# VectorE statistics and normalised tiles in halves, a step apart, in a two-layer transformer kernel

## What was changed

A norm's statistics become two events of two tiles each (`stat`), with a step between them, and so do its normalised tiles (`xn`). Two projections of a half get a step between them. In layer 1 the statistics are taken out of the residual sum of the projection and done by the same two events. At the end of the kernel, where the chain is laid out without steps, the order is: both projections, both halves of the statistics, then the last norm's tiles (`fin`).

```diff
     return [x for j in many for x in job(kind, u, j)]
 
 
+def statistics(u, k, th):
+
+    return [(0, [("stat", u, k, th, 0)]), GAP, (0, [("stat", u, k, th, 1), ("stats", u, k, th)])]
+
+
 def norm(u, k, th):
 
-    return [(0, [("stats", u, k, th)]), GAP, (0, [("xn", u, k, th), ("bias_in", u, k, th)]), GAP,
+    return [*statistics(u, k, th), GAP, (0, [("xn", u, k, th, 0)]), GAP, (0, [("xn", u, k, th, 1), ("bias_in", u, k, th)]), GAP,
             *job("lnT", u, k, th, 0), *job("lnT", u, k, th, 1), GAP]
 
 
 def front(u, th):
 
-    steps = [*job("proj", u, 2 * th), *job("proj", u, 2 * th + 1)]
+    steps = [*job("proj", u, 2 * th), GAP, *job("proj", u, 2 * th + 1), GAP]
     if u < B:
         return steps + norm(u, 1, th)
-    return steps + [GAP, (0, [("stats", u, 1, th)]), GAP, *[(0, [("fin", u, t)]) for t in (4 * th, 4 * th + 1)], GAP,
+    return steps + [*statistics(u, 1, th), GAP, *[(0, [("fin", u, t)]) for t in (4 * th, 4 * th + 1)], GAP,
                     *[(0, [("fin", u, t)]) for t in (4 * th + 2, 4 * th + 3)]]
 
 
...
         return [("mstore", *e[1:]) for e in max_rows(step)] + [("mput", *e[1:]) for e in max_rows(step - 2)]
 
 
-    plan += [("warm", 0), ("stats", 0, 0, 0), ("silu",), ("stats", 0, 0, 1), ("xn", 0, 0, 0)]
+    plan += [("warm", 0), ("stat", 0, 0, 0, 0), ("stat", 0, 0, 0, 1), ("stats", 0, 0, 0), ("silu",)]
+    plan += [("stat", 0, 0, 1, 0), ("stat", 0, 0, 1, 1), ("stats", 0, 0, 1), ("xn", 0, 0, 0, 0), ("xn", 0, 0, 0, 1)]
     add("mod", 0)
     for cc in range(CC):
         add("lnT", 0, 0, 0, cc)
-    plan.append(("xn", 0, 0, 1))
+    plan += [("xn", 0, 0, 1, 0), ("xn", 0, 0, 1, 1)]
     add("qk", 0, 4)
     add("qk", 0, 0)
     for cc in range(CC):
...
             def lnT(e):
                 _, u, k, th, cc, _ = e
                 bank_ = wait_bank(pe, e[:-1])
-                pe.wait_ge(xn_done, 4 * counts[("xn", u, k, th)])
+                pe.wait_ge(xn_done, 2 * counts[("xn", u, k, th, 1)])
                 for t in range(4):
                     mm = pe.transpose(bank_[:, t * P:(t + 1) * P], xn[:, t, cc * P:(cc + 1) * P], idf[:, :])
                 mm.then_inc(job_full, 1)
...
                         link(dve.tensor_scalar(l1c[:, 2 + cc, :], modc[:, 8 + cc, :], b_, None, ALU.mult))
                     dve.tensor_tensor(l1c[:, 2:4, :], l1c[:, 2:4, :], modc[:, 10:12, :], ALU.add).then_inc(modulation_done, 1)
 
-            def stats(e):
-                _, u, k, th = e
+            def stat_(e):
+                _, u, k, th, half = e
                 b = u % B
-                if k == 1 and u >= B:
-
-                    return
                 if k == 0 and u < B:
                     dve.wait_ge(x_in[b][th], 16)
-                for t in range(4 * th, 4 * th + 4):
+                tiles = (4 * th + 2 * half, 4 * th + 2 * half + 1)
+                for t in tiles:
                     i = dve.bn_stats(stat[:, t, :], xs[:, b * TT + t, :])
                 link(i)
-                for t in range(4 * th, 4 * th + 4):
+                for t in tiles:
                     i = dve.bn_aggr(mv[:, t, :], stat[:, t, :])
-                i.then_inc(stats_done, 1)
-                dve.wait_ge(stats_done, counts[e])
+                if half == 0:
+                    link(i)
+                else:
+                    i.then_inc(stats_done, 1)
+                    dve.wait_ge(stats_done, counts[("stats", u, k, th)])
 
             def xn_(e):
-                _, u, k, th = e
-                dve.wait_ge(rstd_done, counts[("stats", u, k, th)])
-                n = counts[e]
-                if n > 1:
-                    prev = [p for p in plan[:plan.index(e)] if p[0] == "lnT"][-1][:-1]
-                    dve.wait_ge(job_full, jobs[prev][0] + 1)
-                if th == 0 and (before := sum(p[0] == "fin" for p in plan[:plan.index(e)])):
-
-                    for k4 in range(4):
-                        dve.wait_ge(out_stored[k4], 16 * before // 4)
-                for t in range(4):
+                _, u, k, th, half = e
+                if half == 0:
+                    dve.wait_ge(rstd_done, counts[("stats", u, k, th)])
+                    if counts[e] > 1:
+                        prev = [p for p in plan[:plan.index(e)] if p[0] == "lnT"][-1][:-1]
+                        dve.wait_ge(job_full, jobs[prev][0] + 1)
+                    if th == 0 and (before := sum(p[0] == "fin" for p in plan[:plan.index(e)])):
+
+                        for k4 in range(4):
+                            dve.wait_ge(out_stored[k4], 16 * before // 4)
+                for t in (2 * half, 2 * half + 1):
                     tt = 4 * th + t
                     dve.tensor_scalar(xn[:, t, :], xs[:, (u % B) * TT + tt, :], mv[:, tt, 0:1], rstd[:, 1, tt:tt + 1],
                                       ALU.subtract, ALU.mult).then_inc(xn_done, 1)
...
                 else:
                     dve.tensor_tensor(xt, bank_, xt, ALU.add).then_inc(job_dve, 1)
                     dve.wait_ge(job_dve, jobs[e][2])
-                    for t in range(t0, t0 + many):
-                        i = dve.bn_stats(stat[:, t, :], xs[:, (u % B) * TT + t, :])
-                    link(i)
-                    for t in range(t0, t0 + many):
-                        i = dve.bn_aggr(mv[:, t, :], stat[:, t, :])
-                    if half_done:
-
-                        n = counts[("stats", u, 1, t0 // 4)]
-                        i.then_inc(stats_done, 1)
-                        dve.wait_ge(stats_done, n)
 
             def gelu(e):
 
...
                                          op0=ALU.mult, op1=ALU.add).then_inc(fin_x, 1)
 
             first = dict(silu=silu, mask=mask_)
-            does = dict(mod=mod, stats=stats, xn=xn_, sm=sm, neg=neg, mrow=mrow_, orec=orec, fin=fin, gelu=gelu)
+            does = dict(mod=mod, stat=stat_, xn=xn_, sm=sm, neg=neg, mrow=mrow_, orec=orec, fin=fin, gelu=gelu)
             for e in plan:
                 if is_job(e) and not is_last(e):
                     continue
...
 
                 readers = [p for p in plan[:plan.index(e)] if p[0] == "fin" and p[2] // 4 == th or p[0] == "xn" and p[3] == th]
                 if readers and readers[-1][0] == "xn":
-                    pool.wait_ge(xn_done, 4 * counts[readers[-1]])
+                    pool.wait_ge(xn_done, 2 * counts[readers[-1]])
                 elif readers:
                     pool.wait_ge(fin_x, counts[readers[-1]])
                 link(pool.tensor_scalar(rstd[:, 0, ts], mv[:, ts, 1], EPS[u // B], 1.0, ALU.add, ALU.mult))
...
             def bias_in(e):
 
                 _, u, k, th = e
-                pool.wait_ge(xn_done, 4 * counts[("xn", u, k, th)])
+                pool.wait_ge(xn_done, 2 * counts[("xn", u, k, th, 1)])
                 if u == 0 and k == 0:
                     pool.wait_ge(rows_done, 1)
                 bias = gbias[:, u % B, k, :] if u < B else row[:, ROWS_KEPT.index("proj1"), :]
...
             for e in plan:
                 if is_job(e) and not is_last(e):
                     continue
-                if e == ("xn", 0, 0, 1):
+                if e == ("xn", 0, 0, 1, 1):
                     pool.wait_ge(xn_done, 8)
                     quarter(0, 0)
                     ones(0)
```

## What the kernel has to compute

```python
# layer 0
mod = silu(c) @ ada_w.T + ada_b
shift_msa, scale_msa, gate_msa, shift_mlp, scale_mlp, gate_mlp = split(mod, 6)
h = layernorm(x) * (1 + scale_msa) + shift_msa
x = x + gate_msa * (softmax(mask(q @ k.T / 4)) @ v @ proj_w.T + proj_b)
h = layernorm(x) * (1 + scale_mlp) + shift_mlp
x = x + gate_mlp * (gelu(h @ fc1_w.T + fc1_b) @ fc2_w.T + fc2_b)
# layer 1 (sln: gamma * (layernorm(h) * ln_g + ln_b) + beta)
h = sln(x)
h1 = x + (softmax(q @ k.T) / 16) @ v @ Wp.T + bp
out = sln(h1) + h1
```

## Baseline

| what | before |
|---|---|
| time, median of 3 runs | 1067.98 us (1064.85 to 1069.47) |
| profiled execution: time / span | 1072.13 us / 1070.1 us |
| TensorE busy (matmul) | 944.3 us, 88% |
| VectorE busy | 781.6 us, 73% |
| ScalarE busy | 665.3 us, 62% |
| GpSimd busy | 260.9 us, 24% |
| chain that ended last, by engine | PE 60%, ACT 11%, DVE 9%, issue 7%, SPq 6% |
| mean granted TensorE clock | 0.944 |

### Its profile

The page is one execution under the profiler, slowest core; times in us unless marked ns, Lnnn a source line. Parts: engine busy times, 40 slices in busy tenths (PEclk is TensorE's granted clock), DMA queues, the critical chain, the costliest instruction groups (busy, mean ns, idle before and its releaser), DMA issues.

```text
span 1070.1 us, 16414 instructions
## 1 busy us (share of the span) xinstructions
PE 944.3 (88%) x5256; PEld 414.3 (39%) x5256; DVE 781.6 (73%) x1429; ACT 665.3 (62%) x1290; POOL 260.9 (24%) x348
## 2 busy tenths in 40 slices
PE   7598779998999889998999999999898899988982
PEld 5353323333444344443444434444433333333321
DVE  5497667798667787667776677867787989999722
ACT  1015455676776657666677756666676668768790
POOL 6145422202221423123222233312221200010011
PEclk8888799998999999999999989999999979989996
DMA  5890084312211621003520235000044422111011
GB/s 184 228 236 25 1 264 101 74 30 57 57 27 37 138 59 28 8 25 82 116 44 20 54 69 131 10 24 22 27 115 88 80 53 56 28 47 33 16 39 31
DMA packets 53574, 73.95 MB, mean 69 GB/s; under 512 B 23101, under 2 KB 30655, under 8 KB 52047
## 3 DMA queue, kind: packets, MB, share of 16 engines
q1 hardware_dynamic: 46398, 69.47, 27.0%
q10 hardware_dynamic: 7092, 3.43, 1.2%
HBM read 40.33 MB, written 28.07 MB: 64 GB/s over the span
## 4 chain that ended last, share of the span: by engine, by line
PE 60%; ACT 11%; DVE 9%; issue 7%; SPq 6%; DMA 3%; POOL 2%; ACTq 1%; POOLq 0%; DVEq 0%
PE acc L803 16%; PE single L773 11%; PE single L787 10%; ACT prob L938 8%; PE single L828 6%; PE single L841 6%; PE single L745 4%; SPq L577 4%; DVE mx L1087 4%; PE single L757 3%; PE single L815 2%; ACT gi L962 2%; PE single L735 1%; DMA qs<-max_rows 1%; ACT ge L963 1%
## 5 line engine op out<-in xcount | busy, mean ns | idle before, releaser
L1087 DVE TENSOR_REDUCE mx<-single 128x1 f32<-128x512 f32 x1024 | 646.0, 684 | 205.7 <-PE single L773 196.6
L938 ACT ACTIVATE prob<-single 128x512 f32<-128x512 f32 x1024 | 539.0, 614 | 208.3 <-PE single L787 207.8
L787 PE MATMUL single<-qs,ks 51*128 51x512 f32 x1024 | 252.6, 492 | 35.3 <-DVE mx L1087 23.7
L803 PE MATMUL acc<-prob,va 128*17 128x512 f32 x2048 | 278.1, 616 | 3.1 <-ACT oraw L949 1.8
L773 PE MATMUL single<-ks,qs 49*128 49x512 f32 x1024 | 228.0, 444 | 50.5 <-ACT prob L938 35.5
L787 PEld LDWEIGHTS single<-qs,ks 51*128 51x128 f32 x1024 | 99.5, 190 | 326.8 <-ACT prob L938 126.1
L773 PEld LDWEIGHTS single<-ks,qs 49*128 49x128 f32 x1024 | 102.4, 196 | 118.6 <-ACT prob L938 76.2
L745 PE MATMUL single<-hT,wqkv 128*128 128x512 f32 x128 | 68.0, 666 | 3.3 <-ACT hT L885 3.3
L1318 POOL TENSOR_SCALAR gi<-gi 128x512 f32<-128x512 f32 x32 | 19.8, 618 | 201.1 <-ACT ge L963 201.1
L803 PEld LDWEIGHTS acc<-prob,va 128*17 128x17 f32 x2048 | 34.3, 96 | 84.9 <-issue 56.1
L828 PE MATMUL single<-hT,wfc 128*128 128x256 f32 x256 | 63.8, 392 | 0.0
(11 more groups left out here) (80 smaller groups left out, 562.4 us busy)
## 6 DMA issues: line engine op xcount, KB each, us to landing
q_rows<-parts SPq DMA_DIRECT2D x93, 128.0 KB, 2.4
qs<-q_rows SPq DMA_DIRECT2D x62, 192.0 KB
k_rows<-parts SPq DMA_DIRECT2D x90, 128.0 KB, 2.4
ks<-k_rows SPq DMA_DIRECT2D x30, 384.0 KB
oT<-oraw SPq DMA_DIRECT2D x128, 32.0 KB, 2.0
osum<-sum_rows SPq DMA_DIRECT2D x32, 128.0 KB
xs<-in_x SPq DMA_DIRECT2D x4, 512.0 KB, 8.0
rec<-oraw SPq DMA_DIRECT2D x128, 2.0 KB, 1.7
```

The source lines that it names most:

```text
L787: mm = pe.matmul(to[t], ks[g][rows, h, s * P:(s + 1) * P], qs[g][rows, h, :], start=True, stop=True)
L803: mm = pe.matmul(acc[h * CW:h * CW + VW, :], va[u % 2][:, s, i % GROUPS * HG + h, :], prob[:, (n - 1) % DEEP, k, :], start=(s == 0), stop= ...
L938: act.activation(prob[:, step % DEEP, h * TILES + t, :], banks(e)[t], ACT.Exp).then_inc(exp_done, 1)
L1087: dve.tensor_reduce(mx[:, item(u, i) % 2, t, h * TQ + qt, kh:kh + 1], banks(e)[t], AX.X, ALU.max).then_inc(mx_out, 1)
```

## Forecast, written ahead of the run

TensorE, busy 88% of the span, was taken to set the pace. Shorter waits of about 14 us, counted as 10 after new ScalarE waits, stood against 1.0 us lost at the end; forecast 1059.5 us, range 1050 to 1068.

## Timing with the edit

The kernel needs nearly the same time, 0.48% less.

The changed kernel takes 1063.88 us (median of 15 runs, 1056.89 to 1071.17), the kernel before in the same comparison 1069.47 us (15 runs, 1064.16 to 1072.72). The ratio is 0.9952, 95% interval 0.9931 to 0.9972: 5.1 us faster, between 3.0 and 7.4.

A forecast was written before the change was run, and what follows sets the result against it.

The forecast's parts named there:

- the likeliest outcome: Whole kernel: faster by over 0.5%, chance 0.57; within 0.5% had 0.30, slower 0.13.
- eight waits of 1.93 us behind residuals: Norms behind residual sums: TensorE's waits shrink 1.2 us at each of four second-MLP residuals, 1.9 us at each of four projections.
- waits for ScalarE: TensorE meets ScalarE later, so some gain turns into these waits: about 14 us of gain counted as 10.
- the first norms: Two norms without a residual and the early 6.7 us wait for a normalised tile: may give 2 us together.
- The end: Last norm: the first half's statistics now stand behind the last residual, moving the kernel's end out by 1.0 us.
- The way to the other side: Layer 1's later query and key stores and loads miss first maxima of units 2 and 3: 7 us each, 1073 us.

## Afterwards

### Why the prediction was right in size and wrong in its main term

The forecast was 8.5 us faster (1059.5 us, range 1050 to 1068); 5.1 us were measured (1063.88 us; 5.6 us by the medians), inside the range and on the forecast side. The reason given for it was wrong, so that the time fell inside the range is luck: the largest term gave nothing in time, and the gain came from a place that had been priced at a part of 2 us. Whether the likeliest outcome came true, faster by over 0.5%, is not settled: it is 0.48% by the ratio, with an interval from 0.28 to 0.69%. The terms of the forecast add up to 9.0 us; it stands at 8.5.

**The main cause.** The gain comes from the two first norms of unit 1 (the second batch element in layer 0), near the start of the attention stream. With the change in these two norms alone the kernel took 1062.28 us against 1067.93 (0.9948); with the change everywhere but there it took 1068.65 (1.0005). In these norms it is not the halving that pays, but that the norm takes two steps longer: with two empty steps there and nothing halved anywhere, which gives every engine but VectorE the order that the halves in these norms give it, the kernel took 1059.53 us against 1069.31 (0.9907). The two steps do two things. TensorE has more to do while GpSimd, late with the biases of unit 0 (5.51 us of them in front of the 1/sqrt), holds VectorE and so the transposes; the wait there went from 6.7 to 4.0 us (to 1.6 us with two empty steps). And unit 1's stores of query and key parts fall behind two other transfers on SyncE's queue, which issues in the list's order: the weights, and the load of the row maxima that the third item (steps 16 to 23) needs. So that load is issued at 134.91 us in place of 153.43 and a wait of 5.60 us is gone. With only these two norms halved and, on that queue alone, the load put behind twelve of those stores again, the wait came back (5.5 us) and the kernel took 1066.14 us against 1069.31: of the 5.7 us, 3.2 were left. One empty step left the load behind twelve stores and the weights, and it gained nothing (1.0023).

**The term that failed: eight waits of 1.93 us behind residuals.** Eight norms stand behind a residual sum, and their burst of statistics holds up maxima that TensorE waits for. The forecast took the four waits behind a second-MLP residual down by 1.2 us each and the four behind a projection to nothing, 12.4 us, less 4 us that would turn into waits for ScalarE. In the trace before, all eight waits are there, at 1.93 or 1.94 us. Behind the second-MLP residuals they hardly shrank (8.1 us together before, 7.6 us after): in the norm shown above one wait became three of 1.08, 0.72 and 0.37 us, since the second half of the statistics and the first two tiles hold maxima up as well. Behind the projections they fell from 7.7 to 4.0 us. And in time even this came to nothing. With the change everywhere but in the two first norms, TensorE's waits for maxima over this stretch (steps 32 to 192) fell by 6.0 us, but those for the load of row maxima rose by 7.4 us, the stretch took 649.1 us against 648.6, and the kernel was level with the one before. ScalarE did not take the gain, contrary to the forecast; the waits for it fell from 23.5 to 21.0 us.

**The term that was mis-sized: the first norms.** The forecast gave 2 us for the two norms without a residual and the early wait of 6.7 us together. With the halves in these two norms alone the kernel was 5.7 us faster by the medians. What was missing is the wait of 5.60 us for the third item's row maxima: it stood in the trace, but was not traced back to the stores ahead of it.

**The end.** The statistics of the last norm moved behind the last residual; 1.0 us was forecast, and the end grew from 14.8 to 15.9 us. This term was right.

**The way to the other side** was seen in part. The forecast feared that the next unit's stores and loads come late by the longer chains and that units 2 and 3 then miss their first maxima, 7 us at each. The stores are late, but neither of the two waited for its first maxima. What waited is an item inside unit 2 (step 176; the unit begins at 128), whose load of row maxima now stands behind 24 stores of unit 3's query and key parts in a row: 7.35 us where it was 1.60, once. The same move of stores pays at the first unit and costs at a later one; the sum happened to be a gain.

**What stays open.** How the 5.7 us are shared between the wait for GpSimd and the queue, since the two runs that move only the load on the queue have intervals that overlap with that of the kernel they start from: 1067.29 us (0.9956 to 1.0012 of the kernel before) with the load put ahead of six stores, 1066.14 us (0.9936 to 0.9996) with it put behind twelve where only the first norms are halved. Next, how much of the gain is the shorter waits and how much the higher clock that came with them. And why one empty step is, by its waits, 1.3 us better in the stretch and yet not faster: TensorE was busy there for 111.2 us against 110.1, at a granted clock of 0.89 against 0.90, and the stretch was as long as before (128.4 us).

### What to carry to other kernels

A step added to a chain is a change of order on every in-order queue, the DMA queue above all: before pricing a shorter burst, follow the longest single waits back to what stands ahead of their transfer. A wait cut into pieces is worth little if each piece meets the same full queue; price all of them. Undo a change in one place alone and everywhere else, as two kernels, before looking for a mechanism: here that took the gain out of eight places and put it into two.

### What the hardware showed beside that

**A small load behind large ones.** The row maxima are two transfers of 8 KB. Behind 3.3 MB of weights issued just ahead on the same queue (256, 1024, 1024, 768 and 256 KB) the second took 7.92 us to land in the kernel with that load moved ahead of one store. Behind twelve stores of parts of 128 KB each, the second transfer of the same load took 1.78 us (chain of the kernel with that load put behind the first two stores):

```profile
152.22 1.78 DMA qs<-max_rows
```

The Trainium skill (DMA: Bandwidth & Descriptors, Queues, rings and completion order) says that SyncE has one ring on each DMA engine and that each engine consumes it in order; these two durations agree.

**A wait is paid twice.** Busy time by stretch in the kernel before, around the wait of 5.60 us (length of the stretch, then PE, PEld, DVE, ACT and POOL busy, granted clock, DMA share, GB/s):

```profile
154.00:158.00 4.00, 0.00 (x0) 0.00 (x0) 0.71 (x2) 0.27 (x1) 0.00 (x0) 1.00 1.05 390
158.00:162.00 4.00, 3.02 (x14) 0.68 (x14) 1.29 (x2) 1.08 (x2) 0.00 (x0) 0.52 0.71 220
```

TensorE does nothing from 154 to 158 us, and when it goes on the granted clock is 0.52, that is nearly all at 1.2 GHz in place of 2.4. The Trainium skill (TensorE: Matmul & The Clock Gate, Part 1) says that the engine's clock is halved when it has been idle and that activity releases it; the two lines agree with the first, and from 166 us on the granted clock is 1.00 again. The 9.5 us that the stretch of steps 1 to 32 got shorter are more than the 5.8 us of waits that it lost (18.1 to 12.3). The rest is in TensorE's busy time, 110.11 us before and 106.25 us after, at a granted clock of 0.90 and 0.95 (columns as above):

```profile
89.34:217.86 128.52, 110.11 (x582) 42.72 (x581) 88.61 (x162) 75.92 (x142) 42.35 (x58) 0.90 0.34 92
```

```profile
90.97:210.01 119.04, 106.25 (x581) 41.12 (x580) 88.73 (x162) 75.71 (x142) 42.47 (x58) 0.95 0.38 100
```

**Runs of one kernel differ with the clock.** Of the 15 runs of the changed kernel the slowest, 1071.17 us, had a mean granted clock of 0.943, and the fastest, 1056.89 us, 0.962. That spread of 14 us is nearly three times the gain, which is why a profiled pair alone would have told a wrong size. The changed kernel also ran at a higher clock: the median of the mean granted clocks is 0.955 over its 15 runs, and 0.947 over the 55 runs of the kernel before that stand beside the experiments. At 0.949 to 0.952 the kernel before took 1067.55 us (median of 16 of these runs) and the changed one 1064.7 us (4 runs), so a part of the gain comes together with the higher clock; no run separates the two.
